# Graph attention over 50,000 sorted edges: two passes over the edge tiles, or one loop with running maxima

## The chip, the core and the metric

The kernel runs on one NeuronCore of a Trainium2 chip. The metric is the device time of one execution in microseconds (us). The engines are called PE (TensorE; PEld is its weight loading), DVE (VectorE), ACT (ScalarE), POOL (GpSimd) and SP (SyncE).
## What is computed

Four graph layers on 3,125 nodes of 256 f32 values and 50,000 edges, sorted by destination, each followed by a residual and a layer norm. The change concerns the third, an attention layer with 4 heads of 64 channels, 4 node types and 8 relations:

```
q_att = einsum("nhd,rhde->rnhe", q, relation_att)
v_msg = einsum("nhd,rhde->rnhe", v, relation_msg)
score = sum(q_att[etype, col] * k[row], -1) * (relation_pri[etype] / sqrt(64))
m     = segment_max(score, col)
ex    = exp(score - m[col])
agg   = segment_sum(ex / segment_sum(ex, col)[col] * v_msg[etype, row], col)
out   = sigmoid(skip)[node_type] * (agg @ a_linears[node_type])
x     = layernorm(x + out)
```

## The kernel before, in words

Edges lie in tiles of 128 (391 in use, `USED`), two tiles make a pair (196), and a pair together with one window of 128 destination nodes (25 windows, `NT`) is an item: 220 items (`ITEMS`), since a pair that crosses a border of windows belongs to more than one.

`attention_tables` first writes, for every node and every relation, a transformed k (`table8k`) and a transformed v (`table8v`), by two indirect stores for each of 28 groups of nodes, and the q of every node (`q_rows`). Then `attention_edges` (L1920) walks the edges twice.

**First pass** (`attention_scores`, L1531). POOL gathers the k rows of each tile (1 KB a row, one indirect DMA a tile, L685, 391 in all). For each item DVE compares the destinations with row numbers (the mask `onehot_t`, L1694), PE multiplies the window's q by it so that each edge has its q in PSUM (L1593), DVE multiplies q and k (`prod`, L1701) and sums each head (L1706). Items go in batches of 16: for a batch PE turns the scores, DVE scans runs of equal destinations for their maxima, PE turns these back (L1604 to L1620, L1714 to L1730), ACT makes a 0/1 matrix for each item (`apart` by Abs, L1668, `score_onehot` by Relu, L1675), PE spreads the tops with it (L1632), DVE reduces them (L1740 to L1750), and one small DVE operation an item, placed in the steps of the next batch, takes the maximum into the window's row of `mx` (L1759).

**Second pass** (`attention_sum`, L1783). POOL gathers the v rows in the same way. For each item DVE makes the mask again (L1873) and the 0/1 matrix again (L1878), PE spreads the final maxima over the edges (L1818), DVE subtracts (L1886), ACT takes the exponential (L1847) and scales half of the heads by it (four copies, L1853), DVE the other half (L1895), PE sums the edges into PSUM (L1829), and DVE adds this to the window's row of `acc` (L1903).

Which rows of `mx`, `acc` and of the ring of gathered rows an item uses stands in a table in SBUF; each engine loads its entries into registers ahead of each item (`ItemRegisters.load`, L652), and the instructions that use them have addresses from registers. SP relays the landings of pairs (L701) and their release (L697). ACT's queue issues the broadcast loads of the destinations (L726). The order of each engine's work is the order of the loops' text; engines meet only at semaphores.

Around it: the loads of `q_rows` into `m.q` (L1933) come first in `attention_edges`; PE's first matmul waits for them. The weights `a_lin` are loaded into `m.q` while the second pass runs (L1937). `attention_output` (L2392) divides, multiplies by these weights and normalises; its first SP instructions load weights of the next layer (L2416), and PE begins with transposes (L2428). The sort stage far ahead of it makes the table of items.

## Time and profile before

| | |
|---|---|
| median of 3 runs | 3797.76 us (3792.55 to 3800.65) |
| profiled execution | 3801.32 us, span 3799.5 us |
| mean granted TensorE clock | 0.877 of full speed |
| PE / PEld / DVE / ACT / POOL busy | 77% / 50% / 56% / 36% / 46% of the span |
| first to last PE or DVE instruction of the two passes | 2276.7 to 3270.3 us |

The span runs from the first to the last instruction of the profiled execution, which took 1.8 us more in all. A busy share is an average over stages that are bound by different things, so the stretch of the two passes has to be read by itself. The granted clock is 1.00 where TensorE ran at its 2.4 GHz and 0.50 where it ran at 1.2 GHz.

### The profile page before, as it was taken

To read this page: it belongs to the slowest core of one execution; us is meant where nothing else is said; L and a number is where in the kernel's file an instruction comes from. 1 tells how busy PE (TensorE), PEld (TensorE's weight loads), DVE (VectorE), ACT (ScalarE), POOL (GpSimd) and SP (SyncE) were. 2 spreads that over 40 slices of the span, in tenths; PEclk is the share of its full clock that TensorE was granted. 3 is DMA by queue.
4 is the path that set the end of the run, shared out by engine and by line. 5 is a ranking of instruction groups with operands and counts; after the bars stand their busy time and mean duration, and the time that the engine had idled before them with its cause. 6 is when DMAs were issued, how large, how long until landed. Compare 5 with 4: busy or idle time off the path is not lost. (4 is left out here: it accounts for less than half of the span.)

```text
span 3799.5 us, 54988 instructions
## 1 busy us (share of the span) xinstructions
PE 2944.1 (77%) x11229; PEld 1892.8 (50%) x11229; DVE 2125.5 (56%) x6065; ACT 1380.2 (36%) x3620; POOL 1760.7 (46%) x1709
## 2 busy tenths in 40 slices
PE   3999930466666666699996967888877888899999
PEld 1444410233333332275553435777666777558787
DVE  9998020455555555555553438888858666751123
ACT  1333300022222122268882433444466555431211
POOL 1887777744444444120013347777767777200000
PEclk9999965688888889899998988778879777899999
DMA  4344410333333333124446776555545555246564
GB/s 138 151 153 156 153 53 3 92 103 110 103 106 101 103 103 106 72 78 126 132 132 225 295 301 171 164 164 164 155 148 173 161 162 162 63 148 203 187 196 166
DMA packets 235686, 539.58 MB, mean 142 GB/s; under 512 B 59172, under 2 KB 83910, under 8 KB 228102
## 3 DMA queue, kind: packets, MB, share of 16 engines
q0 software_dynamic: 80224, 221.15, 19.2%
q1 hardware_dynamic: 108610, 216.26, 17.3%
q10 hardware_dynamic: 46564, 98.88, 7.9%
q8 instruction: 114, 1.87, 0.2%
q14 instruction: 174, 1.43, 0.1%
HBM read 358.90 MB, written 177.22 MB: 141 GB/s over the span
## 5 line engine op out<-in xcount | busy, mean ns | idle before, releaser
L685 POOL DMA_INDIRECT rel_g<-table,rows_i x391 | 391.1, 1000 | 451.3 <-SPq L697 357.3
L330 POOL DMA_INDIRECT records<-rec,slots x391 | 473.9, 1212 | 200.9 <-issue 123.6
L1161 PE MATMUL ps<-cells_wide,cells_near 128*128 128x448 bf16 x980 | 310.1, 411 | 170.3 <-DVE cells_wide L1259 98.8
L685 POOL DMA_INDIRECT score_g<-table8v,rows_i x391 | 380.6, 973 | 132.4 <-issue 114.0
L382 PE MATMUL ps<-w,xt 128*128 128x512 f32 x1000 | 435.2, 594 | 0.6 <-ACT xt L347 0.6
L685 POOL DMA_INDIRECT score_g<-table8k,rows_i x391 | 372.7, 953 | 123.6 <-issue 114.6
L1593 PE MATMUL ps<-q,onehot_t 128*128 x880 | 315.2, 492 | 109.3 <-DVE onehot_t L1694 80.0
L1002 PE MATMUL ps<-rel_g,rel_onehot 128*128 x880 | 298.1, 471 | 128.5 <-issue 82.4
L1829 PE MATMUL ps<-vx,score_onehot 128*128 128x261 f32 x880 | 306.9, 480 | 84.7 <-ACT vx L1853 48.2
L1195 ACT ACTIVATE q<-ps 128x896 f32<-128x896 f32 x100 | 91.9, 919 | 671.8 <-PE ps L1161 671.8
L1034 DVE TENSOR_TENSOR acc<-acc,ps 128x256 f32 x220 | 92.7, 421 | 405.3 <-PE ps L1002 404.7
L1294 PE MATMUL ps<-gcn_parts,gcn_cells 128*128 128x512 f32 x1250 | 306.0, 401 | 12.4 <-DMA gcn_cells<-cells 7.9
L382 PEld LDWEIGHTS ps<-w,xt 128*128 128x128 f32 x1000 | 188.7, 191 | 229.2 <-issue 229.2
L1002 PEld LDWEIGHTS ps<-rel_g,rel_onehot 128*128 128x128 f32 x880 | 177.2, 223 | 237.1 <-issue 218.2
L1161 PEld LDWEIGHTS ps<-cells_wide,cells_near 128*128 128x128 bf16 x980 | 100.6, 103 | 380.1 <-issue 356.4
L1853 ACT ACTIVATE vx<-score_g,vx 128x64 f32 x880 | 234.8, 337 | 109.1 <-SPq L701 75.7
L1294 PEld LDWEIGHTS ps<-gcn_parts,gcn_cells 128*128 128x128 f32 x1250 | 237.5, 190 | 63.7 <-issue 8.7
L1593 PEld LDWEIGHTS ps<-q,onehot_t 128*128 128x128 f32 x880 | 189.7, 238 | 151.0 <-issue 128.7
L1294 PE MATMUL ps<-conv_parts,conv_cells 128*128 128x512 f32 x625 | 244.5, 453 | 4.0 <-DMA conv_cells<-cells 4.0
L1829 PEld LDWEIGHTS ps<-vx,score_onehot 128*128 128x128 f32 x880 | 184.1, 232 | 117.4 <-issue 88.3
L358 ACT ACTIVATE tb<-ps 128x1024 f32<-128x1024 f32 x125 | 128.0, 1024 | 303.2 <-PE ps L382 303.2
L1259 DVE TENSOR_SCALAR cells_wide<-cells_ids,q 128x896 bf16<-128x896 f16 x490 | 210.4, 465 | 1.5 <-PE ps L1161 1.4
(385 smaller groups left out, 5178.1 us busy)
## 6 DMA issues: line engine op xcount, KB each, us to landing
gcn_cells<-cells SPq DMA_DIRECT2D x250, 320.0 KB, 3.6
table<-tb SPq DMA_DIRECT2D x125, 512.0 KB, 2.6
conv_cells<-cells SPq DMA_DIRECT2D x125, 320.0 KB, 3.0
cells<-q ACTq DMA_DIRECT2D x75, 448.0 KB, 2.7
score_dst_bc<-dst_rows ACTq DMA_DIRECT2D x110, 256.0 KB, 3.5
sum_dst_bc<-dst_rows ACTq DMA_DIRECT2D x110, 256.0 KB, 3.6
cells<-q ACTq DMA_DIRECT2D x25, 256.0 KB, 2.0
records<-rec,slots POOLq DMA_INDIRECT x391
```

The costliest lines, as they stand in the source:

```text
L330: pool.indirect_dma_start(out=m.records, out_offset=bass.IndirectOffsetOnAxis(ap=slots[:, j:j + 1], axis=0), in_=rec[:, j, :], in_offset=N ...
L358: nc.scalar.activation(tb[:, g, :].rearrange("p (b c) -> p b c", b=2), m.ps[:, b:b + 2, :], ACT.Copy).then_inc(emptied, 1)
L382: mm = pe.matmul(bank(m, b + h, 0, 512), xt[:, t % 2, k, :], w20[:, k, c:c + 512], start=(k == 0), stop=(k == 1))
L685: pool.indirect_dma_start(out=m.g[:, 2 * slot_of(p) + j, 0:D], out_offset=None, in_=table, in_offset=bass.IndirectOffsetOnAxis(ap=m.rows_i ...
L1002: mm = pe.matmul(bank(m, i % BANKS, 0, D), m.onehot[:, 2 * k + j, :], window(m.g, slot + j, 0, D), start=(j == 0), stop=(j == 1))
L1034: nc.vector.tensor_tensor(acc, acc, bank(m, i % BANKS, 0, D), ALU.add).then_inc(added, 1)
L1161: mm = pe.matmul(out, self.near[:, i // self.BATCH % 2, i % self.BATCH, :], self.wide[:, i % self.HOTS, k * HALF:(k + 1) * HALF], start=Fa ...
L1259: nc.vector.tensor_scalar(self.wide[:, i % self.HOTS, :], self.ids[:, :], self.code_of[:, i:i + 1], None, ALU.is_equal).then_inc(self.wide ...
L1294: mm = pe.matmul(bank(self.m, banks[w % len(banks)], 0, 2 * D), self.a[:, k, at * P:(at + 1) * P], self.m.parts[:, g, :], start=(g == 0), ...
L1593: mm = pe.matmul(bank(m, i % UNROLL, j * D, (j + 1) * D), onehot_t[:, i % 2, j * P:(j + 1) * P], q, start=True, stop=True)
L1829: mm = pe.matmul(bank(m, 4 + kk, 0, ACCW), m.onehot[:, 2 * kk + j, :], vx[:, kk, j, :], start=(j == 0), stop=(j == 1))
L1853: ins = nc.scalar.activation(vx[:, kk, j, h * DK:(h + 1) * DK], window(m.g, slot + j, h * DK, (h + 1) * DK), ACT.Copy, scale=vx[:, kk, j, ...
```

## The change

Both tables become one, `table8`, with k and v of a node and relation side by side (2 KB), stored by one indirect DMA a group. The edges are walked once, in batches of B = 8 items. At step i of the loop PE spreads q for item i, DVE multiplies and reduces item i-1, and behind that run the batch's turns and scan (its maxima are taken in the one step `maxed_at`, all eight in turn), the spread of the maxima (17 items back), the subtraction and exponential (18), the weighing (19), the sum (20) and the addition (21). The maxima are running ones: where a batch opens in a window that has sums already, `rescale` on ACT takes the exponential of old minus new maximum, and DVE multiplies the window's sums by it. The sum of an item goes into `acc` by `scalar_tensor_tensor` with a 0/1 `carry`, because the loaded q lies in `acc` too: q of window w in tile w+1, its sums in tile w. The masks of 20 items and the 0/1 matrices of 16 lie where `x` and other tiles were; so `x` is stored to DRAM in the tables stage and loaded back at the end of the loop. The second mask, the second 0/1 matrix and the second gathers go. Registers: DVE loads three in one instruction and one in each of three others per item. The loads of `a_lin` move to the head of `attention_output`. The sort stage gets a few small DVE steps for the new columns.

```diff
+KV_RING = 22
...
+            step(nc.vector.tensor_tensor(m.items[:, :, I_KV], item_f[:, 1, :], item_f[:, 0, :], ALU.subtract))
...
+    B, R = 8, KV_RING
+    MASKS, ONES, TAIL = 20, 16, 19
+    SPREAD, TURN, BACK, MIXED = (0, 1, 2), 3, 4, (5, 6, 7)
+    AT = 2 * P + 64
+    BEST = P
...
+    repeat_at = {items[0] + 2: b for b, items in enumerate(batches)}
+    near_at = {items[0] + 4: b for b, items in enumerate(batches)}
+    turn_at = {items[0] + B + 1: b for b, items in enumerate(batches)}
+    back_at = {items[0] + B + 3: b for b, items in enumerate(batches)}
+    best_at = {items[0] + B + 4 + k: (b, items[3 * k:3 * k + 3]) for b, items in enumerate(batches) for k in range(3)}
+    found_at = {items[0] + 2 * B - 1: b for b, items in enumerate(batches)}
+    maxed_at = {items[0] + 2 * B: b for b, items in enumerate(batches)}
+    APART, HOT = 5, 6
+    SPREAD_BACK, DIFF, WEIGH, SUM, ADD = 17, 18, 19, 20, 21
+    total = ITEMS + ADD + 1
...
+            sp.wait_ge(m.cleared, 1)
+            sp.dma_start(m.acc[:, 1:NT + 1, 0:D], m.q_rows[0:ROWS, :].rearrange("(t p) d -> p t d", p=P)).then_inc(m.q_back, 16)
+
+            def pair(p, k, by, releases):
+                sp.wait_ge(gathered[k], by)
+                sp.sem_inc(arrived, 1)
+                if releases:
+                    items = sp.value_load(m.release[0:1, bass.ds(p - RELAY_LAG, 1)], min_val=1, max_val=ITEMS)
+                    sp.wait_ge(summed, items)
+                    sp.sem_inc(released, 1)
+
...
+            rows = m.x_rows.rearrange("(t p) d -> p t d", p=P)
+            sp.wait_ge(max_spread, ITEMS)
+            sp.dma_start(m.x[:, 0:MASKS, :], rows[:, 0:MASKS, :]).then_inc(m.x_back, 16)
+            sp.wait_ge(summed, ITEMS)
+            sp.dma_start(m.x[:, MASKS:NT, :], rows[:, MASKS:NT, :]).then_inc(m.x_back, 16)
+            sp.wait_ge(m.x_back, 32)
...
+            for p in range(PAIRS):
+                if p >= R:
+                    pool.wait_ge(released, p - R + 1)
+                for j in range(min(2, USED - 2 * p)):
+                    t = 2 * p + j
+                    pool.indirect_dma_start(
+                        out=kv[:, p % R, j, :], out_offset=None, in_=m.table8[0:ROWS * RELS8, :],
+                        in_offset=bass.IndirectOffsetOnAxis(ap=m.rows_i[:, ROWS8, t:t + 1], axis=0)
+                    ).then_inc(gathered[p % R], 16)
...
+            def spread_q(i):
                 pe.wait_ge(spread_ready, i + 1)
...
+                if i >= 3:
+                    pe.wait_ge(multiplied, i - 2)
                 for j in (0, 1):
...
+                    mm = pe.matmul(bank(m, SPREAD[i % 3], j * D, (j + 1) * D), mask(i)[:, j * P:(j + 1) * P],
+                                   window(m.acc, regs.win(i) + 1, 0, D), start=True, stop=True)
                 mm.then_inc(q_spread, 1)
                 regs.load(i + 1)
...
+            def spread_max(k):
+                pe.wait_ge(maxed, batches[k // B][-1] + 1)
+                if k >= 3:
+                    pe.wait_ge(diff_ready, k - 2)
+                if k >= 6:
+                    pe.wait_ge(added, k - 5)
+                for j in (0, 1):
+                    o = AT + j * HEADS
+                    mm = pe.matmul(bank(m, MIXED[k % 3], o, o + HEADS), mask(k)[:, j * P:(j + 1) * P],
+                                   window(m.mx, late.win(k)), start=True, stop=True)
+                mm.then_inc(max_spread, 1)
+                late.load(k + 1)
+
+            for i in range(total):
+                if i < ITEMS:
+                    spread_q(i)
+                if i in near_at:
+                    turn_near(near_at[i])
+                if i in turn_at:
+                    turn_scores(turn_at[i])
+                if i in back_at:
+                    turn_tops(back_at[i])
+                if i in best_at:
+                    spread_best(*best_at[i])
+                if 0 <= i - SUM < ITEMS:
+                    sum_rows(i - SUM)
+                if 0 <= i - SPREAD_BACK < ITEMS:
+                    spread_max(i - SPREAD_BACK)
...
+                if i - 1 in near_at:
+                    keep_near(near_at[i - 1])
+                if i - 1 in back_at:
+                    keep_tops(back_at[i - 1])
+                if 0 <= i - APART < ITEMS:
+                    distance(i - APART)
+                if 0 <= i - HOT < ITEMS:
+                    one_hot(i - HOT)
+                if i - 1 in maxed_at and maxed_at[i - 1] >= 1:
+                    rescale(maxed_at[i - 1])
+                if 0 <= i - DIFF < ITEMS:
+                    weigh(i - DIFF)
...
+            regs = ItemRegisters(dve, m, "edge_k", I_NEED, I_KV + 1)
+            wins = ItemRegisters(dve, m, "edge_win", I_WIN, I_WIN + 1)
+            rows = ItemRegisters(dve, m, "edge_w", I_KV, I_KV + 1)
+            into = ItemRegisters(dve, m, "edge_acc", I_WIN, I_WIN + 1)
...
+            def masks(i):
+                if i >= MASKS:
+                    dve.wait_ge(max_spread, i - MASKS + 1)
+                dve.wait_ge(loaded[i % SPREADS // 2], 16 * (i // SPREADS + 1))
+                nc.vector.tensor_scalar(mask(i), dst_bc[:, i % SPREADS, :], m.rowid[:, :], None,
+                                        ALU.is_equal).then_inc(spread_ready, 1)
+
+            def multiply(i):
+                dve.wait_ge(q_spread, i + 1)
+                dve.wait_ge(arrived, regs.need(i))
+                if i >= 2:
+                    dve.wait_ge(scored, i - 1)
+                part = kv[:, bass.ds(regs.kv(i), 1), :, 0:D].rearrange("p a j d -> p (a j) d")
+                nc.vector.tensor_tensor(prod[:, i % 2, :, :], part,
+                                        bank(m, SPREAD[i % 3], 0, 2 * D).rearrange("p (j d) -> p j d", j=2),
+                                        ALU.mult).then_inc(multiplied, 1)
+                regs.load(i + 1)
+                dve.wait_ge(multiplied, i + 1)
+                if i >= 4 * B:
+                    dve.wait_ge(diff_ready, (i // B - 3) * B)
+                nc.vector.tensor_reduce(score(i), prod[:, i % 2, :, :].rearrange("p j (h d) -> p (j h) d", h=HEADS),
+                                        AX.X, ALU.add).then_inc(scored, 1)
+
...
+            def maxima(b):
+                items = batches[b]
+                dve.wait_ge(best_ready, 2 * b + 2)
+                if b >= 1:
+                    dve.wait_ge(max_spread, items[0])
+                    dve.wait_ge(maxed, items[0])
+                    first = window(m.mx, wins.win(items[0]))
+                    if b >= 2:
+                        dve.wait_ge(shifted, b - 1)
+                    nc.vector.tensor_copy(old[:, b % 2, :], first).then_inc(kept, 1)
+                    dve.wait_ge(kept, b)
+                for k in items:
+                    mx = window(m.mx, wins.win(k))
+                    if k >= 1:
+                        dve.wait_ge(maxed, k)
+                    nc.vector.tensor_tensor(mx, mx, best2[:, b % 2, k % B, :], ALU.max).then_inc(maxed, 1)
+                    wins.load(k + 1)
+                    if k == items[0] and b >= 1:
+                        home = window(m.mx, into_first(b))
+                if b >= 1:
+                    dve.wait_ge(maxed, items[-1] + 1)
+                    if b >= 3:
+                        dve.wait_ge(factored, b - 2)
+                    nc.vector.tensor_tensor(moved[:, b % 2, :], old[:, b % 2, :], home, ALU.subtract).then_inc(shifted, 1)
+
...
+            def differences(k):
+                dve.wait_ge(max_spread, k + 1)
+                if k >= 2:
+                    dve.wait_ge(exp_ready, k - 1)
+                nc.vector.tensor_tensor(diff[:, k % 2, :], score(k), bank(m, MIXED[k % 3], AT, AT + 2 * HEADS),
+                                        ALU.subtract).then_inc(diff_ready, 1)
+
+            def weigh(k):
+                part = kv[:, bass.ds(rows.kv(k), 1), :, D:D + 2 * DK].rearrange("p a j d -> p (a j) d")
+                dve.wait_ge(exp_ready, k + 1)
...
+                rows.load(k + 1)
+
+            def add(k):
+                b = k // B
+                acc = window(m.acc, into.win(k))
+                dve.wait_ge(summed, k + 1)
+                dve.wait_ge(max_spread, min(k + SUM - SPREAD_BACK + 1, ITEMS))
+                if k >= 1:
+                    dve.wait_ge(added, k)
+                if k % B == 0 and b >= 1:
+                    dve.wait_ge(factored, b)
...
+                nc.vector.scalar_tensor_tensor(acc, acc, m.carry[:, k:k + 1], bank(m, MIXED[k % 3], 0, ACCW), ALU.mult,
+                                               ALU.add).then_inc(added, 1)
+                into.load(k + 1)
+
+            load_open(1)
+            for i in range(total):
+                if i < ITEMS:
+                    masks(i)
+                if i in repeat_at:
+                    repeat(repeat_at[i])
+                if i - 2 in near_at:
+                    starts(near_at[i - 2])
+                if i - 1 in turn_at:
+                    running(turn_at[i - 1])
+                if i in found_at:
+                    candidates(found_at[i])
+                if i in maxed_at:
+                    load_open(maxed_at[i] + 1)
+                    maxima(maxed_at[i])
+                if 0 <= i - DIFF < ITEMS:
+                    differences(i - DIFF)
+                if 0 <= i - ADD < ITEMS:
+                    add(i - ADD)
+                if 0 <= i - WEIGH < ITEMS:
+                    weigh(i - WEIGH)
+                if 1 <= i <= ITEMS:
+                    multiply(i - 1)
...
+                pool.wait_ge(even, 4 * i + 4)
+                pool.wait_ge(odd, 4 * i + 4)
+                pool.indirect_dma_start(out=table, out_offset=where,
+                                        in_=tb[:, i % 2, :, :, :].rearrange("p r j d -> p (r j d)"),
+                                        in_offset=None).then_inc(stored[i % 2], 16)
...
+                if i >= 2:
+                    eng.wait_ge(stored[i % 2], 16 * (i // 2))
                 eng.wait_ge(product, i * 8 + g + 1)
-                copy(tb[:, j, :, h * DK:(h + 1) * DK], bank(m, 4 + g % 4, 0, 512).rearrange("p (r e) -> p r e", r=RELS8)).then_inc(done, 1)
+                copy(tb[:, i % 2, :, j, h * DK:(h + 1) * DK], bank(m, 4 + g % 4, 0, 512).rearrange("p (r e) -> p r e", r=RELS8)).then_inc(done, 1)
...
+            sp.dma_start(m.x_rows.rearrange("(t p) d -> p t d", p=P), m.x[:, :, :]).then_inc(m.x_kept, 16)
...
+            for ty in range(NTYPES):
+                sp.dma_start(m.q[:, 0:2 * NTYPES, :].rearrange("p (k t) d -> p k t d", t=NTYPES)[:, :, ty, :],
+                             a.a_lin[ty].rearrange("(k p) d -> p k d", p=P)).then_inc(m.out_weights, 16)
```

Not shown: `repeat`, `starts`, `running` and `candidates` do what their namesakes of the first pass do, for 8 items; `weigh` on ACT is the exponential and the four copies as before.

## Rows read from the trace of the kernel before

**Rows 1.** Timeline, first pass: start, duration, engine, instruction, [idle before it].

```profile
2726.85 0.35 DVE L1694 TENSOR_SCALAR onehot_t<-score_dst_bc,rowid 128x256 f32<-128x256 f32 x1
...
2727.11 0.16 DVE L1759 TENSOR_TENSOR mx<-mx,best 128x4 f32 x1
2727.25 0.69 DVE L1701 TENSOR_TENSOR prod<-score_g,ps 128x512 f32<-128x512 f32 x1
2727.30 0.95 POOL L685 DMA_INDIRECT score_g<-table8k,rows_i  x1 [0.30 <-issue]
2727.33 0.73 PEld L1593 LDWEIGHTS ps<-q,onehot_t 128*128 128x128 f32 x4 [0.35 <-issue]
...
2727.98 0.69 DVE L1706 TENSOR_REDUCE scores<-prod 128x8 f32<-128x512 f32 x1
2728.14 0.58 PEld L1632 LDWEIGHTS ps<-topx,score_onehot 128*128 128x128 f32 x4
...
2728.58 0.34 DVE L1694 TENSOR_SCALAR onehot_t<-score_dst_bc,rowid 128x256 f32<-128x256 f32 x1
```

**Rows 2.** Timeline, second pass, DVE, then weight loads.

```profile
2830.34 0.14 DVE L1886 TENSOR_TENSOR diff<-scores,ps 128x8 f32<-128x8 f32 x1
2830.62 0.44 DVE L1895 TENSOR_TENSOR vx<-score_g,vx 128x256 f32<-128x256 f32 x1
2830.99 0.41 DVE L1903 TENSOR_TENSOR acc<-acc,ps 128x261 f32 x1
2831.32 0.35 DVE L1873 TENSOR_SCALAR onehot_t<-sum_dst_bc,rowid 128x256 f32<-128x256 f32 x1
...
2829.60 0.74 PEld L1829 LDWEIGHTS ps<-vx,score_onehot 128*128 128x128 f32 x4 [0.22 <-issue]
2830.37 0.63 PEld L1818 LDWEIGHTS ps<-mx,onehot_t 128*128 128x128 f32 x4
```

**Rows 3.** Register loads, L652, two stretches: duration ns min/median/max.

```profile
L652 DVEq TENSOR_LOAD <-items x9: 281/281/288, 2766.6 to 2771.4; - x9
...
L652 DVEq TENSOR_LOAD <-items x4: 722/724/728, 2820.2 to 2825.9; - x4
```

**Rows 4.** Groups by line, both passes: busy us, mean ns | idle before, releasers.

```profile
L1725 DVE TENSOR_TENSOR_SCAN runs<-gaps,ps 128x128 f32<-128x128 f32 (+1 forms) x14 | 5.8, 413 | 2.8 <-PE ps L1611 2.8
...
L1853 ACT ACTIVATE vx<-score_g,vx 128x64 f32 x880 | 234.8, 337 | 109.1 <-SPq L701 75.7 <-ACT vx L1847 33.2
L1668 ACT ACTIVATE apart<-cols,near_s 128x128 f32<-128x128 f32 x440 | 151.7, 392 | 139.3 <-PE ps L1632 81.9 <-DVE onehot_t L1694 52.5 <-issue 1.2
L1675 ACT ACTIVATE score_onehot<-apart,ones 128x256 f32<-128x256 f32 x220 | 108.4, 493 | 0.0
...
L1847 ACT ACT_TABLE_LOAD x1 | 1.3, 1283 | 19.3 <-DVE diff L1886 19.3
```

**Rows 5.** Timeline of DVE, end of the first pass.

```profile
2769.02 0.16 DVE L1759 TENSOR_TENSOR mx<-mx,best 128x4 f32 x1 [0.44 <-DVE mx L1759]
```

**Rows 6.** Timeline of PE and PEld, first matmul and around the end.

```profile
2276.73 2.50 PE L1593 MATMUL ps<-q,onehot_t 128*128 x5 [27.15 <-DMA q<-q_rows]
...
3260.98 1.20 PEld L1818 LDWEIGHTS ps<-mx,onehot_t 128*128 128x128 f32 x4
...
3272.80 0.69 PE L2428 MATMUL ps<-ident,acc 128*128 128x128 f32 x4 [3.03 <-DVE acc L2483]
```

**Rows 7.** Stretches: length; PE, PEld, DVE, ACT, POOL busy; PEclk, DMA, GB/s.

```profile
3272.00:3280.00 8.00, 6.33 (x11) 2.93 (x12) 3.13 (x13) 1.28 (x4) 0.00 (x0) 0.61 0.29 93
2150.00:2200.00 50.00, 48.98 (x203) 22.61 (x200) 23.32 (x40) 25.16 (x48) 18.14 (x19) 1.00 0.74 297
```

**Rows 8.** DMA issues: count, KB each, us to landing.

```profile
q<-q_rows SPq DMA_DIRECT2D x1, 3200.0 KB, 19.0
...
q<-in_a_lin SPq DMA_DIRECT2D x4, 256.0 KB, 4.1
```

**Rows 9.** Waits of DVE, 500 to 700 us: total, times, longest.

```profile
DVE cell_by L536 <- PE ps L399: 134.3, 1, 134.3
```

More of the change, by code:

```diff
@@ L1647, in scalar, with _, keep_near @@
+            regs.free()
+            late.free()
+        @block.scalar
+        def _(act):
+            regs = ItemRegisters(act, m, "edge_v", I_KV, I_KV + 1)
+            for i in range(SPREADS - 2):
+                spread_rows(act, nc, m, dst_bc, i, spread_ready, loaded)
+            def keep_near(b):
                 n = 2 * HEADS * len(batches[b])
@@ L1967 @@
+            for r in opened:
+                dve.free_register(r)
+            regs.free()
+            wins.free()
+            rows.free()
+            into.free()
 class TileNorm:
@@ L2606, in four_graph_layers @@
         m.gathered = sems(ctx, nc, "all", *(f"gathered{k}" for k in range(SLOTS)))
+        m.more_gathered = sems(ctx, nc, "all", *(f"gathered{k}" for k in range(SLOTS, KV_RING)))
         m.gather_stages = 0
```

608 lines of the change are left out of this document (228 added, 380 removed).

## The prediction

> **What bounds the two passes now.** I read the timeline of all engines in each pass first, since a busy share averages over both. POOL issues a gather for 0.95 us, pauses 0.30 us, and issues the next: 1.25 us [rows 1]. A pass has 391, so 391 x 1.25 = 489 us, two passes 978 us; the stretch from the first matmul at 2276.7 us to the last addition at 3270.3 us is 993.6 us. So the gathers' issue on POOL paces both passes, and the others wait for it on average, though not always: in [rows 1] DVE is behind and follows itself, mask to mask in 2728.58 - 2726.85 = 1.73 us. The reader should see two bounds close to each other, since taking one away exposes the other.
>
> **What the change takes from POOL.** One gather fetches k and v. If a 2 KB row is issued like a 1 KB row (no row here shows one; lower bound 1.25 us, upper bound twice that), POOL needs 489 us instead of 978. At 1.25 us it is far from the end and no longer bounds the loop. What does is the next engine.
>
> **DVE, a plain step.** I count from start to start, since neighbours overlap. Mask to the next operation 0.26, multiplication to reduction 0.73, reduction to mask 0.60 [rows 1]; subtraction 0.28, weighing 0.37, addition 0.33 [rows 2]. Sum 2.57 us an item. The second mask, the 0/1 matrices and the maximum in each step go; the multiply-and-add in one instruction instead of the plain addition I put at +0.05. Then the queue: a load of one register took 281 ns, of three 722 ns [rows 3]. After the change each item has one load of three and three of one: 0.72 + 3 x 0.28 = 1.56 us on the same queue, and the instructions behind them carry addresses from registers. Behind an operation that runs long (the multiplication) a load is covered; between subtraction, addition and weighing two loads meet operations of 0.3 to 0.4 us, and I take 0.07 us as not covered. Together 2.69 us, x 8 = 21.5 us a batch. Lower bound 2.45 (the sum of [rows 1, 2] with tighter overlap), upper 2.85 (a whole load of 0.28 us exposed).
>
> **DVE, once a batch.** The scan, its neighbours and the reduction of the tops are some ten operations of 0.15 to 0.41 us (the scan took 413 ns on 128 columns [rows 4]); with repeating the near ids and multiplying `acc` by the factor I take 2.8 us. Before, such a batch had 16 items, now 8. The maxima no longer stand one in a step. Eight in turn, each waiting for the one before and behind its own register load: such a chain stands at the end of the first pass, 0.16 us of work and 0.44 us of idle, 0.60 us from one to the next [rows 5]. With a copy before and a subtraction behind, I take 0.55 + 8 x 0.55 + 0.35 = 5.3 us, bounds 0.2 us each (2.5 in all) and 0.6 us each (5.7).
>
> **PE.** By its weight loads a step holds 0.8 for q [rows 1], 0.77 for the sum and 0.63 for the maxima [rows 2]: 2.2 us at the full clock, below DVE's 2.69. It costs three things nevertheless. First, `maxima` waits for `max_spread`, the last thing of PE's same step, and that step begins only after this step's mask: mask, 2.2 us of PE, and the semaphore, less what DVE had in hand: 2.0 us a batch in which DVE stands still. Second, in three steps of each batch PE spreads tops for 3, 3 and 2 items, 0.58 us each [rows 1]: 3.9 + 3.9 + 3.4 = 11.2 us against DVE's 8.1 + 1.2 in the same steps, so +2.0 us. Third, while DVE does the maxima PE has nothing: some 5.3 us, and the rest of the step. After a break of 3.0 us behind the last sum the clock was on average 0.61 over the next 8 us [rows 7], with the first transposes at its start [rows 6]; at the two levels 1.0 and 0.5 that is 6.2 us at 1.2 GHz. At that level the four weight loads of the maxima took 1.20 us [rows 6], 0.63 us at the full one [rows 2], so a step of PE is some 4.1 us. One and a half such steps lose 3.1 us of PE's time, of which 0.5 us a step was in hand: between 1.4 and 2.3, I take +1.7 us a batch.
>
> ACT has per item two distances (0.78), a one-hot (0.49), an exponential (some 0.2) and four copies (1.35) [rows 4]: 2.8 us. That is above DVE's plain step but far below the average over a batch, and it catches up while DVE does the maxima; I put it at nothing. Without that break it would be next in line.
>
> **The loop.** 21.5 + 2.8 + 5.3 + 2.0 + 2.0 + 1.7 = 35.3 us a batch, x 27.5 batches = 971 us. Some 21 steps more for filling and draining, each short and bound by latency, at 1 us: 992 us. Before it was 993.6. So the change gives back on DVE almost exactly what it takes from POOL: -2 us.
>
> **Around the loop.** PE's first matmul waits 27.15 us for q [rows 6], whose 3,200 KB took 19.0 us to land [rows 8]. Now it shares the engines with gathers of twice the bytes: +7 (0 to 12). `x` comes back at the end: 3.28 MB at the 297 GB/s of the tables stage [rows 7] is 11 us and some 2 us to the semaphore, or 19 us at q's rate; its first 20 tiles are issued five or six steps before the end, so 6 us lie under the loop: +7 (4 to 14). SP holds both, and behind SP's wait is the end of the block, so nothing of `attention_output` starts before. There `a_lin`'s weights were covered by the second pass; now PE's first products wait for four loads of 4.1 us [rows 8] issued one after another, where its transposes began 2.1 us after SP's first load: +3 (0 to 5). Tables: PE is busy 48.98 of 50 us [rows 7], and one store for two takes issue from POOL, which was not the bound; the store of `x` adds 3.3 MB of writes to a stage that moved 297 GB/s with a DMA share of 0.74: -2 (-5 to +5). The small steps of the sort stage lie in a wait of DVE for PE of 134 us [rows 9]: 0; uncovered they would be 8 us. Sum +15.
>
> **Total.** -2 + 15 = +13 on the profiled execution's 3801.3 us, which is 3.6 us above the median of the runs: 3797.8 + 13 = 3811 us.
>
> **Rivals.**
> A (my forecast, 0.45): as above, 3780 to 3850 us. The ends are DVE's plain step at 2.55 and 2.85 us (x 220: -31, +35).
>
> B (0.27), faster: the waits between PE and DVE don't add. PE's q has three banks and can be a step ahead, the idle stretch is too broken up to move the clock, and DVE goes at its own sum: 1.7 and 2.1 us less per batch, x 27.5 = -104, 3707 us; with all queue costs covered (2.6 x 8 + 2.8 + 5.3 = 28.9 us a batch) 3630, and up to 3790. For it: DVE's operations follow each other with no gap in [rows 1, 2] despite the loads. Against: a mask stands first in DVE's step, and PE can't spread q for an item without it, so PE is never more than one item ahead. It decides from where PE's break after each batch falls below the 3.0 us of [rows 6] or the clock stays 1.00.
>
> C (0.17), slower: the clock stays at 1.2 GHz for two further steps of each batch, since PE, waiting for DVE in between, is never fully busy. Then PE's 4.1 us bound two more steps: 2 x (4.1 - 2.69) x 27.5 = +78, and 3 x 0.58 us of tops at half speed +17: 3906 us. For it: in [rows 7] the clock rose behind 8 us in which PE was busy for 6.33; here it would be busy 2.2 of 2.7. Against: nothing shows that such a share is too low.
> The Trainium skill, TensorE: Matmul & The Clock Gate, Part 1, says that the idle array is the throttled state and that sustained activity releases it. By that rule the break of every batch costs a stretch at 1.2 GHz, so the sum would be that of A or C, not B; the fall behind the break of [rows 6] agrees.
>
> D (0.02): exponentials now alternate with Abs and Relu on ACT. If that costs a table load each way, ACT has 2 x 1.28 us more [rows 4], 2.8 + 2.6 = 5.4 us an item, 1.0 above the 4.41 of A: +217, 4028 us. Against: 220 exponentials and 880 copies alternate after one single load.
> The Trainium skill, ScalarE: Activation LUTs, Table sets: the hidden batching unit, says that cheap functions (relu, copy, abs) are in every set. By it no load is added; the single load of [rows 4] agrees for copies, and no row shows Abs beside Exp.
>
> E (0.03): a gather of 2 KB rows takes twice as long: 391 x 2.5 = 978 us, the pace of before. It would hide DVE's 971, 3811 to 3818 us.
>
> The remaining 0.06 is for what I don't see, most of it a cheaper step.
>
> **Numbers.** A measurement of this kernel can tell about 0.2% (7.6 us) from no change, that is 3790.2 to 3805.4 us. Faster: 0.02 of A, 0.26 of B, 0.05 of the rest: 0.33. Same: 0.07 of A, 0.01 each of B and E, 0.02 others: 0.11. Slower: 0.36 of A, 0.17 C, 0.02 D, 0.01 E: 0.56. The range takes in most of B and C: 3670 to 3925 us leaves out a quarter of B, a third of C and all of D, 0.2 in all. A alone: 3780 to 3850 us.
>
> **What would show it.** POOL at 391 gathers of 0.95 us, with idle time that ends with SP's release. DVE's masks 2.6 to 2.8 us apart in plain steps; eight `mx` operations in a row, 0.5 to 0.6 us apart; in front of them about 2 us of idle on DVE, waiting for PE. A clock of 0.5 in the steps behind each, 1.00 later in the batch. The loop 990 us long, and 5 to 10 us of DMA alone between the last addition and the first transpose. I am wrong if DVE's plain step comes out by its queue, not by its operations (over 3 us: +68 us), if the maxima take 0.2 us each (-77 us), or if the clock never falls.

## The result and the profile after

The changed kernel takes 3890.29 us (median of 8 runs, 3884.58 to 3893.64), the kernel before beside it 3797.56 us: a ratio of 1.0243, interval 1.0232 to 1.0254. That is 93 us slower. The forecast was 3811 us, the range 3670 to 3925 us. The profiled execution took 3882.94 us, 81.6 us more than that of before; the sums below are made against this difference. It is 7 us shorter than the median of the runs, and that of before was 4 us longer than its median: these 11 us stand in no trace that was read, and nothing below accounts for them.

The loop first. POOL's gathers, from the page:

```profile
L1654 POOL DMA_INDIRECT edge_kv<-table,rows_i x391 | 370.8, 948 | 638.3 <-SPq L1630 560.9
```

391 in place of 782, 0.95 us each as in [rows 1] though the rows are twice as long, and POOL is idle for 561 us until SP releases a slot. POOL has left the path. DVE's groups of instructions from 2200 to 3360 us (busy, mean ns | idle before and its releasers) show who took it:

```profile
L1853 DVE TENSOR_TENSOR edge_prod<-edge_kv,ps 128x512 f32<-128x512 f32 x220 | 151.0, 686 | 63.3 <-issue 34.8 <-PE ps L1670 27.9 <-SPq L1626 0.2
L1860 DVE TENSOR_REDUCE edge_scores<-edge_prod 128x8 f32<-128x512 f32 x220 | 150.9, 686 | 39.0 <-DVE edge_prod L1853 35.3
...
L1930 DVE TENSOR_TENSOR mx<-mx,edge_best 128x4 f32 x220 | 36.1, 164 | 80.0 <-DVE mx L1930 73.6 <-DVE edge_old L1924 6.4
L1953 DVE TENSOR_TENSOR edge_diff<-edge_scores,ps 128x8 f32<-128x8 f32 x220 | 35.3, 161 | 81.5 <-PE ps L1725 81.5
...
L1924 DVE COPY edge_old<-mx 128x4 f32 x27 | 4.6, 170 | 75.5 <-issue 68.1 <-PE ps L1725 7.4
```

Read the idle time, not the busy time: 75.5 us before the copy of the old maxima, 81.5 us for PE before the subtraction, 80 us inside the chain of maxima, and 35 + 35 us before multiplication and reduction that have no releaser but DVE's own queue. Of the 27.9 us for PE before the multiplication 22.8 us are a single wait, that of the first product for q at 2284.77 us, which belongs to the filling of the loop; what is left is 162 us, or 5.9 us for each of 27.5 batches, in which DVE waits for PE. The profile names no releaser for most of the idle time before the copy ("issue"). What ends it is read from the program, where `maxima` waits for PE's last spread of its step: that ends at 2803.4 us below, and the copy starts at 2803.66.

One plain step, and the step of the maxima, in DVE's timeline (`x` is the tile in which the masks lie):

```profile
2800.36 0.34 DVE L1844 TENSOR_SCALAR x<-edge_dst_bc,rowid 128x256 f32<-128x256 f32 x1
2803.66 0.17 DVE L1924 COPY edge_old<-mx 128x4 f32 x1 [2.96 <-issue]
2804.06 0.16 DVE L1930 TENSOR_TENSOR mx<-mx,edge_best 128x4 f32 x1 [0.23 <-DVE edge_old L1924]
2804.61 0.16 DVE L1930 TENSOR_TENSOR mx<-mx,edge_best 128x4 f32 x1 [0.39 <-DVE mx L1930]
...
2808.46 0.16 DVE L1953 TENSOR_TENSOR edge_diff<-edge_scores,ps 128x8 f32<-128x8 f32 x1
...
2822.91 0.34 DVE L1844 TENSOR_SCALAR x<-edge_dst_bc,rowid 128x256 f32<-128x256 f32 x1
2823.17 0.15 DVE L1953 TENSOR_TENSOR edge_diff<-edge_scores,ps 128x8 f32<-128x8 f32 x1
2823.25 0.48 DVE L1980 SCALAR_TENSOR_TENSOR acc<-acc,carry,ps 128x261 f32 x1
2823.78 0.43 DVE L1960 TENSOR_TENSOR edge_vx<-edge_kv,edge_vx 128x256 f32<-128x256 f32 x1
2824.42 0.69 DVE L1853 TENSOR_TENSOR edge_prod<-edge_kv,ps 128x512 f32<-128x512 f32 x1 [0.21 <-issue]
2825.29 0.69 DVE L1860 TENSOR_REDUCE edge_scores<-edge_prod 128x8 f32<-128x512 f32 x1 [0.18 <-DVE edge_prod L1853]
2825.89 0.34 DVE L1844 TENSOR_SCALAR x<-edge_dst_bc,rowid 128x256 f32<-128x256 f32 x1
```

A plain step is 2825.89 - 2822.91 = 2.98 us, with 0.21 and 0.18 us of it idle. The maxima stand 0.53 to 0.55 us apart (0.60 in [rows 5]), and the step opens with 2.96 us of nothing. (In the second step behind the maxima, where the addition stands close behind the subtraction, the multiplication comes without a gap: such a step is 2.59 us, as from 2811.43 to 2814.02.) PE at the same place, in its timeline and in stretches of 4 us (length, busy of PE, PEld, DVE, ACT, POOL, clock, DMA share, GB/s):

```profile
2802.88 0.50 PE L1725 MATMUL ps<-mx,x 128*128 x4
2811.93 2.07 PE L1670 MATMUL ps<-acc,x 128*128 x4 [8.55 <-DVE x L1844]
...
2814.01 1.95 PE L1713 MATMUL ps<-edge_vx,edge_hots 128*128 128x261 f32 x4
```

```profile
2807.00:2811.00 4.00, 0.00 (x0) 0.00 (x0) 2.37 (x8) 2.20 (x9) 0.00 (x0) 0.59 0.13 52
2811.00:2815.00 4.00, 3.07 (x8) 2.36 (x9) 3.78 (x11) 2.46 (x10) 0.00 (x0) 0.50 0.15 46
2815.00:2819.00 4.00, 4.00 (x15) 3.41 (x14) 1.89 (x5) 2.02 (x8) 1.89 (x2) 0.63 0.30 83
2819.00:2823.00 4.00, 3.29 (x18) 2.52 (x17) 3.22 (x8) 2.71 (x10) 2.05 (x3) 1.00 0.57 161
```

PE does nothing for 8.5 us of each batch, until DVE's next mask; the clock falls, and the first step behind the break takes 4.5 us (2811.93 to 2816.46). In some batches the clock falls a second time, behind 8 us in which PE was at work (two stretches from the batch before):

```profile
2782.00:2790.00 8.00, 8.00 (x56) 7.37 (x54) 5.94 (x15) 5.68 (x20) 3.78 (x4) 1.00 0.62 181
2791.00:2799.00 8.00, 8.00 (x25) 6.88 (x26) 4.51 (x14) 3.87 (x15) 1.89 (x2) 0.50 0.17 53
```

The 27 copies of the old maxima mark the batches. From the first at 2352.2 us to the last at 3323.8 us are 26 periods of 37.4 us; the same count gives the period of every run below. The last two are short (33.9 and 29.1 us), since no items come in any more; the first 24 take 37.9 us. In 19 of these 24 the clock falls once, behind the break, and they take 37.4 us; in the five others it falls a second time, and they take 39.6 us.

At both ends of the loop:

```profile
2253.19 0.36 SPq L1622 DMA_DIRECT2D acc<-q_rows  x1
...
2282.44 3.49 PE L1670 MATMUL ps<-acc,x 128*128 x8 [39.34 <-DMA acc<-q_rows]
...
3342.03 0.49 DVE L1980 SCALAR_TENSOR_TENSOR acc<-acc,carry,ps 128x261 f32 x1 [0.72 <-PE ps L1713]
3349.76 1.92 SPq L2463 DMA_DIRECT2D q_late<-in_a_lin  x4
...
3355.64 1.12 PE L2478 MATMUL ps<-ident,acc 128*128 128x128 f32 x4 [13.76 <-DMA q_late<-in_a_lin]
```

The loop is 3342.5 - 2282.4 = 1060.1 us, 66.5 more than before. q is issued 4.2 us earlier than before (2257.39 us) and takes 29.2 us to PE's first matmul, 9.9 more. From the last addition to PE's first transpose are 13.1 us, before 2.5: +10.7. Together 66.5 - 4.2 + 9.9 + 10.7 = 82.9 of the 81.6 us.

### The profile page after: what moved, and what is told of

Its sections match the earlier page's. It is cut to its first block and busy times, and to the rows that moved or that the text cites. A ratio compares the mean times of both kernels' runs of the same rounds, so it can differ in the third digit from the quotient of the medians.

```text
span 3881.1 us, 52206 instructions
## 1 busy us (share of the span) xinstructions
PE 2862.1 (74%) x11271; PEld 1830.8 (47%) x11271; DVE 2057.0 (53%) x5656; ACT 1378.1 (36%) x3675; POOL 1350.1 (35%) x1290
## 5 line engine op out<-in xcount | busy, mean ns | idle before, releaser
L1654 POOL DMA_INDIRECT edge_kv<-table,rows_i x391 | 370.8, 948 | 638.3 <-SPq L1630 560.9
L1670 PE MATMUL ps<-acc,x 128*128 x880 | 290.5, 460 | 356.8 <-DVE x L1844 317.5
L1670 PEld LDWEIGHTS ps<-acc,x 128*128 128x128 f32 x880 | 175.3, 221 | 391.2 <-issue 373.2
L1803 ACT ACTIVATE edge_vx<-edge_kv,edge_vx 128x64 f32 x880 | 234.8, 337 | 33.1 <-ACT edge_vx L1796 1.4
L1796 ACT ACTIVATE edge_vx<-edge_diff 128x8 f32<-128x8 f32 x220 | 46.3, 210 | 473.8 <-DVE edge_diff L1953 473.8
L1713 PE MATMUL ps<-edge_vx,edge_hots 128*128 128x261 f32 x600 | 196.2, 457 | 12.1 <-DVE edge_vx L1960 12.0
L847 DVE TENSOR_SCALAR_CACHE_REDUCE acc<-ps,tile_key 128x128 f32<-128x128 f32 x391 | 131.3, 349 | 118.3 <-PE ps L836 70.5
```

The costliest lines, as they stand in the source:

```text
L847: nc.vector.tensor_scalar(self.junk[:, i % 2, :], bank(m, self.SPREAD[i % 3], 0, P), m.tile_key[:, i:i + 1], 0.0, ALU.is_lt, ALU.add, accu ...
L1654: pool.indirect_dma_start(out=kv[:, p % R, j, :], out_offset=None, in_=m.table8[0:ROWS * RELS8, :], in_offset=bass.IndirectOffsetOnAxis(ap ...
L1670: mm = pe.matmul(bank(m, SPREAD[i % 3], j * D, (j + 1) * D), mask(i)[:, j * P:(j + 1) * P], window(m.acc, regs.win(i) + 1, 0, D), start=Tr ...
L1713: mm = pe.matmul(bank(m, MIXED[k % 3], 0, ACCW), onehot(k)[:, j * P:(j + 1) * P], vx[:, k % 3, j, :], start=(j == 0), stop=(j == 1))
L1803: ins = nc.scalar.activation(vx[:, k % 3, j, h * DK:(h + 1) * DK], rows, ACT.Copy, scale=vx[:, k % 3, j, D + h:D + h + 1])
```

## The experiments

| run | median us | ratio to before, interval | batch us |
|---|---|---|---|
| changed kernel | 3890.3 | 1.0243 (1.0232 to 1.0254) | 37.4 |
| half_gathers (kernel before, half of the gathers) | 3689.3 | 0.9707 (0.9687 to 0.9727) | |
| loads_moved | 3810.3 | 1.0036 (1.0026 to 1.0046) | 34.6 |
| max_last | 3795.2 | 0.9987 (0.9976 to 0.9998) | 34.1 |
| warm_pe | 3930.1 | 1.0321 (1.0273 to 1.0370) | 39.2 |
| warm_short | 3884.9 | 1.0225 (1.0199 to 1.0250) | 37.0 |
| masks_ahead | 3738.0 | 0.9837 (0.9822 to 0.9852) | 31.9 |
| max_regs (on max_last) | 3764.7 | 0.9913 (0.9897 to 0.9929) | 32.9 |
| x_wait | 3889.6 | 1.0236 (1.0222 to 1.0250) | 37.5 |
| loads_ahead | 3706.7 | 0.9754 (0.9738 to 0.9770) | 30.7 |
| all_late | 3749.5 | 0.9867 (0.9850 to 0.9883) | 32.7 |
| all_ahead | 3692.4 | 0.9736 (0.9701 to 0.9771) | 30.4 |
| fewer_loads | 3580.9 | 0.9431 (0.9404 to 0.9458) | 26.3 |

Where a gain comes from is best seen by what DVE's time goes to. The next table has the mean of the first 24 periods of each trace, counted on DVE's timeline from start to start: the operations of the eight plain steps (with their idle time that no other engine ends), the chain of maxima, and the idle time that PE ends or that stands before the copy. The scan and its neighbours take 2.3 to 2.4 us in every one of them.

| run | period us | plain steps us (idle in them) | maxima us | waits for PE and before the copy us |
|---|---|---|---|---|
| changed kernel | 37.9 | 25.2 (3.0) | 4.9 | 5.4 |
| loads_moved | 34.9 | 22.5 (0.2) | 4.9 | 5.2 |
| max_last | 34.8 | 25.2 (2.9) | 4.9 | 2.2 |
| max_regs | 33.4 | 25.4 (3.1) | 3.0 | 2.5 |
| masks_ahead | 32.0 | 24.4 (2.7) | 4.9 | 0.5 |
| loads_ahead | 30.8 | 22.1 (0.2) | 4.9 | 1.5 |
| all_late | 33.1 | 24.1 (2.6) | 3.1 | 3.5 |
| all_ahead | 30.8 | 23.4 (2.3) | 3.0 | 2.0 |
| fewer_loads | 26.3 | 20.3 (0.1) | 2.9 | 0.7 |

**half_gathers: what POOL's pace was worth.** It leaves out half of the fetching: one gather for each pair, the other tile's rows a constant; `per(m)` is 1 in the two attention passes, and the counts that SP waits for follow it.

```diff
-        for j in range(min(2, USED - 2 * p)):
+        for j in range(min(per(m), USED - 2 * p)):
```

> This is the kernel before with one gather for each pair of tiles in both attention passes, the second tile's rows being a constant: it leaves out half of the fetching, and nothing else of the work. If the issue of gathers on POOL paces both passes (my theory of before), each pass falls to what DVE and PE need, 220 x 1.73 us and 220 x 1.65 to 2.0 us, about 790 us for the loop in place of 993.6: 3590 to 3620 us. If the passes are paced by another engine or by the chain between engines anyway (rival), the time stays within 15 us of 3798.

Measured: 110 us less; the two passes take 892 us, not 790. POOL waits 203 us in each pass for SP's releases:

```profile
POOL score_g L694 <- SPq L706: 203.2, 86, 5.3
```

So POOL did pace both passes, but only 102 of the 489 us of issue that the change takes away were to be had: the rest of the passes needs 892 us without it. The steps of 1.73 us that I had read from a timeline are there, but they are the shortest: with the scans of each batch and the waits of DVE and PE for each other the mean is 892 / 440 = 2.03 us an item. The run halves the bytes as well as the issues. That the issue is what counts is read from the trace of before, in which POOL waited for SP's release for only 23 us of both passes.

**loads_moved: the register loads.**

```diff
-            regs = ItemRegisters(dve, m, "edge_k", I_NEED, I_KV + 1)
+            regs = ItemRegisters(dve, m, "edge_k", I_NEED, I_NEED + 1)
+            slots = ItemRegisters(dve, m, "edge_s", I_KV, I_KV + 1)
...
                 regs.load(i + 1)
+                slots.load(i + 1)
...
                                         AX.X, ALU.add).then_inc(scored, 1)
+                if i - WEIGH + 2 >= 1:
+                    rows.load(i - WEIGH + 2)
+                if i - ADD + 2 >= 1:
+                    into.load(i - ADD + 2)
...
-                rows.load(k + 1)
+                if k + 1 >= ITEMS + 2 - WEIGH:
+                    rows.load(k + 1)
...
-                into.load(k + 1)
+                if k + 1 >= ITEMS + 2 - ADD:
+                    into.load(k + 1)
```

> The kernel after, with DVE's load of three registers split into the two that are used, and all four loads put behind the multiplication and the reduction (0.69 us each). Theory Q (the loop is longer than I forecast because register loads are not covered: 0.18 us before each reduction and 0.21 us before each multiplication of a 2.98 us step): the step falls to 2.6 us where DVE sets the pace, five to eight steps of each batch, 45 to 85 us less than 3890, so 3805 to 3845 us. Rival P (PE and its clock set the pace of most steps): less than 15 us gained, 3875 to 3890 us.

80 us less, all that theory Q gave. The first load is one register shorter, by one that DVE's steps took nothing from; the rest is the same work, with loads of 0.28 us behind operations of 0.69 us. The plain steps of a batch fall by 2.7 us, as their idle time goes from 3.0 to 0.2 us, and the waits for PE stay (5.4 and 5.2 us): rival P is out.

**max_last and max_regs: the maxima.** First `maxima(...)` goes from the head of DVE's step to its end; then, besides, the registers of the eight maxima are loaded one a step ahead.

```diff
                 if 1 <= i <= ITEMS:
                     multiply(i - 1)
+                if 0 <= i - B - 1 < ITEMS:
+                    dve.load([wins[(i - B - 1) % B]], m.items[0:1, i - B - 1, I_WIN:I_WIN + 1])
+                if i in maxed_at:
+                    load_open(maxed_at[i] + 1)
+                    maxima(maxed_at[i])
```

> The kernel after, with the eight maxima of a batch put behind the rest of DVE's step, no wait removed. Theory: DVE's 2.75 us idle before the copy of the old maxima is only the wait for PE's same step; DVE's own 2.7 us of work now covers it, 27 x 2.75 = 74 us less than 3890, so 3810 to 3830 us; PE's break shrinks from 8.5 to some 5.5 us. Rival: the wait moves on to the next step (PE starts that step late in any case, behind the same maxima), under 15 us gained.

> The run with the maxima last in the step (3795 us), and besides the window's register of each maximum loaded one a step ahead, not between the maxima. Theory Q: of the 0.53 us from one maximum to the next 0.28 is the load; without it 0.25 us, 8 x 0.28 x 27.5 = 62 us less, 3725 to 3745 us. Rival: the chain is bound by the wait of each maximum on the one before (0.37 us idle, whatever loads stand between), and the loads in the other steps add cost: 3790 to 3800 us.

The first gave 95 us, more than the 74 of the wait itself: the idle time before the copy falls from 2.8 to 0.3 us a batch, and the wait before the subtraction from 2.5 to 1.9 us, with a break of PE of 6 us in place of 8.5. The second gave 31 us more, half of what I expected, and was neither theory's number. The chain did shorten as theory Q has it, to 0.29 us a maximum:

```profile
2815.53 2.30 DVE L1930 TENSOR_TENSOR mx<-mx,edge_best 128x4 f32 x8 [0.23 <-DVE edge_old L1924]
```

That is 1.9 us a batch; the period fell by 1.2 us. The plain steps, into which the loads were put, took 0.2 us more and the waits 0.3 us more; that the loads are the cause of both no run shows by itself.

**warm_pe and warm_short: the clock.** Added multiplications of constants on PE behind `spread_max` in the step of the maxima, 48 and 30.

```diff
+                if i in maxed_at and maxed_at[i] >= 1:
+                    for _ in range(30):
+                        pe.matmul(bank(m, BACK, D, D + P), m.ident[:, :], m.cols[:, :], start=True, stop=True)
```

> The kernel after, with 48 added multiplications of constants (128 x 128 f32, some 6.7 us at the full clock) on PE in its 8.5 us break of each batch; their output isn't read. Theory C (the clock at 1.2 GHz behind the break costs time): the clock stays 1.00, PE's steps behind the break take 2.2 instead of 4.1 us, and the 1.5 us wait of DVE two steps later goes: 40 to 55 us less than 3890, so 3835 to 3850 us. Rival Q (DVE would be as late without it): at most 10 us gained, or some lost where the added work delays PE's next step.

> The kernel after with 30 added multiplications of constants in PE's break, not 48. The run with 48 took 0.217 us for each, 10.4 us in all, so it made PE's next step 2.6 us late (27 x 2.6 = 70 us) and ended 40 us above the kernel after; what is left, some 30 us, I put down to the clock. 30 take 6.5 us and end inside the break of 8.0 us. Theory C: 25 to 50 us less than 3890, so 3840 to 3865 us. Rival: the clock gives nothing and the 30 us were slack that PE had, 3880 to 3895 us.

With 48 the filler was longer than the break, and the run was 40 us slower: inconclusive. The filler took 10.96 us in that trace, 0.23 us for each multiplication and neither the 6.7 us first expected nor the 10.4 us read afterwards; 30 took 6.95 us at the full clock. With 30 the run was 5 us faster (intervals 1.0199 to 1.0250 and 1.0232 to 1.0254 overlap). By the total the rival is right and theory C's 25 to 50 us are not there. The periods of the trace, one by one, say something else:

```profile
2955.10:2992.50 37.40, 24.71 (x131) 21.33 (x131) 24.68 (x68) 18.79 (x67) 13.25 (x15) 0.86 0.44 128
```

```profile
2890.70:2926.40 35.70, 29.53 (x194) 26.60 (x193) 24.74 (x69) 18.76 (x67) 14.82 (x16) 1.00 0.52 147
2962.10:3001.60 39.50, 35.66 (x194) 31.47 (x193) 24.91 (x69) 18.78 (x67) 13.16 (x15) 0.83 0.39 116
3037.50:3083.50 46.00, 42.27 (x194) 36.96 (x193) 24.89 (x69) 18.98 (x67) 13.23 (x15) 0.70 0.35 99
```

The first line is a period of the changed kernel in which the clock falls once, the others are periods of warm_short. In 8 of its first 24 periods the clock stays at 1.00 throughout, and they take 35.2 to 36.0 us, 35.7 in the mean, where the changed kernel's with one fall take 37.4. DVE's wait of 1.5 us two steps behind the maxima (1.54 us before 2816.64 in the changed kernel) is gone in them. So the fall behind the break does cost 1.7 us a batch, as forecast, and the filler gets it back where the clock stays up. But in the 16 other periods the clock falls somewhere else in the batch, once or twice or for a long stretch (DVE waits 13.6 us for PE in the period of 46 us), and they take 39.0 us in the mean. The two cancel, and why the clock falls there stays open.

**masks_ahead: the order within a step.**

```diff
+            masks(0)
             for i in range(total):
-                if i < ITEMS:
-                    masks(i)
+                if i + 1 < ITEMS:
+                    masks(i + 1)
```

> The kernel after, with DVE making the mask of item i+1 at the head of step i, so that PE may be a step ahead; no work is left out. Theory S (the waits between PE and DVE come from the mask that stands first in DVE's step, so that PE is never more than one item ahead): the 2.75 us before the copy of the old maxima shrink to under 1 us, the waits for PE behind it shrink too, 60 to 110 us less than 3890, 3780 to 3830 us. Rival: PE is late by its own work and clock, under 20 us gained.

152 us less, more than theory S asked, and the largest gain of a single edit on the changed kernel: no work is left out, no wait removed, one operation made a step early. DVE's waits for PE fall from 5.4 to 0.5 us a batch. DVE's timeline, and PE's first wait behind the maxima:

```profile
2800.97 0.34 DVE L1844 TENSOR_SCALAR x<-edge_dst_bc,rowid 128x256 f32<-128x256 f32 x1
2801.23 0.16 DVE L1924 COPY edge_old<-mx 128x4 f32 x1
2801.62 0.16 DVE L1930 TENSOR_TENSOR mx<-mx,edge_best 128x4 f32 x1 [0.23 <-DVE edge_old L1924]
...
2809.12 0.42 PE L1686 MATMUL ps<-ident,edge_scores 128*64 128x128 f32 x1 [6.51 <-DVE edge_scores L1860]
```

The copy follows the mask at once. PE still has a break of 6.5 us and the clock still falls behind it (0.50 over 2808 to 2812 us), but in the steps up to the next batch DVE hardly waits for PE. So the fall behind the break costs hardly anything once PE may be a step ahead.

**x_wait: the end of the loop.** SP's wait for `x` is dropped, and DVE waits for it ahead of its first use.

```diff
-            sp.wait_ge(m.x_back, 32)
...
+            dve.wait_ge(m.x_back, 32)
             for i in range(NT + 1):
```

> The kernel after, in which not SP at the end of the loop but DVE in the output stage, ahead of the first use, waits for x. By my forecast 7 us of x's load lie open: 6 to 8 us less than 3890. Rival: the weights of that stage queue up behind x on the same engines, and PE waits as long: 0 to 3 us less.

No change that can be told (1.0236, 1.0222 to 1.0250). The rival was right: PE's transposes still wait for the weights, now 10.6 us behind the last addition in place of 13.1. The weights are issued at once, but behind `x`, and take 7.3 us to land where they took 3.6. The 2.5 us that the trace still shows are within what the rival allowed, and too few to be told in the time.

```profile
3353.17 0.49 DVE L1979 SCALAR_TENSOR_TENSOR acc<-acc,carry,ps 128x261 f32 x1 [0.70 <-PE ps L1712]
...
3363.74 1.12 PE L2477 MATMUL ps<-ident,acc 128*128 128x128 f32 x4 [10.71 <-DMA q_late<-in_a_lin]
```

**loads_ahead, all_late, all_ahead: edits together.** The first is loads_moved with masks_ahead; the second loads_moved, max_last, max_regs and x_wait; the third that with masks_ahead.

> Two single edits together: the masks a step ahead (3738 us) and the register loads behind the two long operations (3810 us alone, 80 less than the kernel after). Theory: with PE no longer waited for, DVE's step is bound by its own queue and operations everywhere, so the loads give at least what they gave alone, 60 to 85 us: 3655 to 3680 us. Rival: ACT (2.6 to 2.8 us an item) or PE is the next bound and takes it back: under 30 us, 3710 to 3740 us.

> The maxima last in the step, their registers loaded ahead, DVE's other loads behind the long operations, x waited for by DVE, the mask still first in its own step. If the costs are separate, 3765 (maxima last, registers ahead) less 70 to 80 for the loads: 3685 to 3700 us. Rival: PE, still only one item ahead, takes most of it back: 3730 to 3760 us.

> The same with the masks a step ahead: the version that the runs so far point to. Separate costs: 3738 less 60 to 80 for the loads and 50 to 60 for the maxima's registers: 3600 to 3630 us, well below the kernel before. Rival: ACT's 2.6 to 2.8 us an item and PE's 22 us a batch at the full clock, more at 1.2 GHz, stop it earlier: 3650 to 3690 us.

Every one fell short of "separate costs": 31 us for the loads where they gave 80 alone, 3749 and 3692 us for the two others. The rivals had named ACT and PE. In loads_ahead PE is a part of it: the plain steps fall by 2.2 us a batch, and the waits before the copy and for PE grow by 1.0 us. In all_late and all_ahead most of it is DVE's queue again: between the reduction and the mask there is an idle 0.37 us in a plain step.

```profile
2820.88 0.69 DVE L1861 TENSOR_REDUCE edge_scores<-edge_prod 128x8 f32<-128x512 f32 x1
2821.94 0.35 DVE L1844 TENSOR_SCALAR x<-edge_dst_bc,rowid 128x256 f32<-128x256 f32 x1 [0.37 <-issue]
```

Three loads stood behind the reduction, 0.84 us and more behind 0.69. Moving loads covers them only while there is an operation left to stand behind.

**fewer_loads: the loads themselves.** On all_ahead: a register stays loaded from an item's first use to its last (24 for slots, 16 for windows), so three loads an item, not five.

```diff
-            rows = ItemRegisters(dve, m, "edge_w", I_KV, I_KV + 1)
-            into = ItemRegisters(dve, m, "edge_acc", I_WIN, I_WIN + 1)
+            slots = [dve.alloc_register(f"edge_slot{k}") for k in range(24)]
+            wins = [dve.alloc_register(f"edge_win{k}") for k in range(2 * B)]
```

> The version with all moves (3692 us), in which DVE now idles 0.38 us before most masks because three loads stand behind the reduction. Here a register once loaded is kept until its item is added (16 registers of windows, 24 of slots), so that DVE has three loads of one register an item in place of five, two behind the multiplication and one behind the reduction. Theory Q: the 0.38 us go in 150 to 200 of the steps, 45 to 75 us less, 3615 to 3650 us, until ACT (2.8 us an item) or PE is the bound. Rival: PE and its clock are the bound already, under 15 us gained.

3580.9 us, 111 us less than all_ahead and 5.7% less than the kernel before; more than theory Q's 45 to 75 us. The idle time in the plain steps goes from 2.3 to 0.1 us a batch, which is what theory Q counted; the waits fall by 1.3 us besides.

```profile
2820.99 0.34 DVE L1843 TENSOR_SCALAR x<-edge_dst_bc,rowid 128x256 f32<-128x256 f32 x1
...
2822.06 0.68 DVE L1852 TENSOR_TENSOR edge_prod<-edge_kv,ps 128x512 f32<-128x512 f32 x1
2822.77 0.69 DVE L1861 TENSOR_REDUCE edge_scores<-edge_prod 128x8 f32<-128x512 f32 x1
2823.37 0.34 DVE L1843 TENSOR_SCALAR x<-edge_dst_bc,rowid 128x256 f32<-128x256 f32 x1
```

A plain step is 2.38 us with no gap in it, below the 2.57 us that I had summed from operations before any queue cost.

## Why the prediction was right in sign and 79 us short

Right: POOL leaves the path, the 2 KB gather is issued like the 1 KB one (rival E is out), DVE becomes the bound, the maxima form a chain at a register load each, DVE stands still before it, PE's break lowers the clock, and the loop gets nothing back for a pass saved. Slower was given 0.56. ACT's exponentials beside Abs and Relu cost nothing (rival D): among ACT's groups the loop has a single table load.

```profile
L1796 ACT ACT_TABLE_LOAD x1 | 1.3, 1283 | 0.0
```

The terms of a batch, forecast and measured (mean of the 24 full periods):

| term | forecast us | measured us |
|---|---|---|
| eight plain steps | 21.5 | 25.2 |
| scan, its neighbours and the factor | 2.8 | 2.4 |
| maxima | 5.3 | 4.9 |
| DVE waits for PE: maxima, tops, clock | 2.0 + 2.0 + 1.7 = 5.7 | 5.4 |
| sum | 35.3 | 37.9 |

**The step that failed is DVE's plain step.** It was put at 2.69 us, at most 2.85, and came to 3.15 in the mean (25.2 / 8). I put 0.07 us for loads that aren't covered; 0.38 us a step were idle behind the queue (3.0 / 8), and 0.39 in the step shown (0.21 + 0.18). I had covered the load of three registers (0.72 us) by the multiplication (0.69 us) and not seen that it is longer and that the reduction stands right behind it; nor that the load behind the weighing stands right before the multiplication. (One of the three single loads stands between the maxima, not in the plain step, so its queue holds 1.28 us and not 1.56.) loads_moved showed this as the cause: with the loads behind the two long operations the plain steps fall by 2.7 us a batch and the other terms hardly move, 80 us in all. The rest of the excess, 0.15 us a step, is in the operations: behind a wait for PE the addition starts 0.30 us after the subtraction (2816.64 to 2816.94), otherwise 0.08 us (2823.17 to 2823.25). I had taken all neighbours as overlapping alike.

The other three terms are right within 0.4 us each, the waits for PE too. That these come so close is in part luck: their forecast had no second fall of the clock, which costs 5 x 2.2 = 11 us.

The 24 full periods exceed the forecast by 61 us (2.6 each). The rest of the loop took 151.4 us, where 3.5 batches of 35.3 and 21 us make 144.6, 7 us more; the draining steps at 3330 to 3335 us stand 2.6 us apart, with PE at 1.2 GHz, where I had put 1 us. Together 61 + 7 = 68 us, which takes the loop from 992 to 1060 us. Of the 79 us by which the time was missed, 68 are these, 1 stands around the loop, and the other 10 are the difference between the profiled executions and the medians, which no trace shows.

**Around the loop** the sum was 15 us and 16.4 us came. q cost 9.9 (7 forecast), the stages ahead -4.2 (-2), the end 10.7 (10). But the end's terms don't add as I put them: with x's wait taken away the weights come behind x, land after 7.3 in place of 3.6 us, and PE starts only 2.5 us earlier. The end is close to one queue of transfers.

**The rivals.** C's 3906 us is nearer to 3890 than A's 3811, but its mechanism is hardly what ran: the clock is back at 1.00 by 2819 us, within two steps behind the break, about as in A, and not two steps later. What C has right is that the clock can be down without a long break of PE: it falls a second time in five batches of 24, for 11 us in all. Its own sum was off too: 3 x 0.58 us of tops in each of 27.5 batches are 48 us, not 17, so it would have been some 3937 us. B said that the waits between PE and DVE don't add and 3707 us (with 2.1 us taken off for a term that is 2.0 in the sum); they do add here, because a mask stands first in DVE's step. I had named just this against B, and masks_ahead, which takes that reason away, came to 3738 us. My 1.7 us a batch for the clock agrees with the periods of warm_short in which it stays up (37.4 - 35.7); for all batches together no run shows it, since no run kept the clock up in all of them.

What the Trainium skill, TensorE: Matmul & The Clock Gate, Part 1, says of an idle array agrees with the trace: the clock falls with the 8.5 us break and comes back under load. The second fall doesn't fit it: at 2790.7 us the clock went to 0.50 in a pause of 0.55 us (2790.28 to 2790.84), and PE had been at work since 2780.3 us with no longer pause than that. Here the measurement decides. In masks_ahead and all_ahead the fall behind the break stays and most of the time is won back.

## What to carry to other kernels

Taking an engine off the path is worth the distance to the next bound, not its own time: 102 us here of 489. When two loops are merged into one, add up each engine's queue beside its operations: in this loop every register load of 0.28 us needed a long operation of its own to stand behind, and the cheapest load was a value kept. And read a run's periods one by one before calling an idea dead by its total: warm_short's mean hid a gain of 1.7 us in a third of its batches and a loss in the others taken together. And where one engine's step begins with what another engine needs, make that one step ahead; it was worth 152 us without less work.

## What the runs showed of the hardware that I had not expected

A multiplication of 128 x 128 f32 by 128 columns cost 0.23 us in a row of its like (48 in 10.96 us at a granted clock of 1.00). The clock can fall with PE at work but for a pause of 0.55 us: in five of 24 batches of the changed kernel, as at 2790.7 us. Work put into PE's break kept the clock at 1.00 for 8 whole batches of 24, and in the others it fell elsewhere, with the mean granted clock at 0.899 in place of 0.881. Weights of 256 KB landed 7.3 us after their issue behind the load of x, 3.6 us without it. A maximum that depends on the one before follows it after 0.29 us if no register load stands between, 0.53 us with one. A gather of 128 rows of 2 KB took 0.948 us of POOL, of 1 KB 0.95 us.
